# Self-attention of a two-layer decoder: scores by quarters of TensorE's rows, a new order of work, and half of the exponentials by head

### What does this kernel compute?

```python
q, k, v = _rope(x @ wq.T), _rope(x @ wk.T), _rope(x @ wv.T)
wqi, wki, wvi = jnp.split(in_proj_w, 3, axis=0)
bqi, bki, bvi = jnp.split(in_proj_b, 3, axis=0)
qh = (q @ wqi.T + bqi).reshape(b, m, h, hd)
kh = (k @ wki.T + bki).reshape(b, m, h, hd)
vh = (v @ wvi.T + bvi).reshape(b, m, h, hd)
scores = jnp.einsum('bqhd,bkhd->bhqk', qh, kh) / jnp.sqrt(jnp.float32(hd))
scores = jnp.where(causal, scores, jnp.float32(-jnp.inf))
attn = jax.nn.softmax(scores, axis=-1)
o = jnp.einsum('bhqk,bkhd->bqhd', attn, vh).reshape(b, m, d)
return o @ out_w.T + out_b
...
x = _layernorm(x + _L0_attn_ref(x, ...), axis=-1)
```

### What does the change do?

The outputs of the query and key projections are reordered on the host so that each quarter of 32 rows holds two heads. Only two masked copies of the queries are left; VectorE writes them with bias and scale in one instruction for each half. A score matmul contracts the 32 rows of one quarter, and successive ones take different quarters and different banks; the four causal masks go ahead of all of them. The first projection runs two sequences ahead, the store two behind, and x has four buffers. TensorE's order of work is new. In banks 2 and 3 VectorE takes the negated maximum only, and ScalarE takes the exponential from PSUM with it as bias, one head at a time. The rotation's products take one instruction each for q, k and v together.

```diff
-    x = [st.sb(f"x{k}", [ROWS, D]) for k in (0, 1)]
+    x = [st.sb(f"x{k}", [ROWS, D]) for k in range(4)]
...
+    hm = st.sb("hm", [P, 2])
+    hms = st.sb("hms", [P, 2])
...
-    qT = st.sb("qT", [P, KC, ROWS])
     kT = st.sb("kT", [P, KC, ROWS])
-    qm = st.sb("qm", [P, KC, HPC, ROWS])
+    qm = st.sb("qm", [P, KC, 2, ROWS])
...
+    in_prj = prj[:, :, :].rearrange("p w (c n) -> p w c n", c=KC)
+    xT_at = ps_p[:, 1, D:D + KC * ROWS]
...
+                if at.on(2):
+                    need(pool, s["rope_mul"], i + 3)
+                    need(pool, s["v_ps"], i + 2)
                     pool.tensor_tensor(rot[:, :, 0, :], pc[:, :, 0, :], psn[:, :, 1, :], ALU.add)
                     pool.tensor_tensor(rot[:, :, 1, :], pc[:, :, 1, :], psn[:, :, 0, :], ALU.subtract).then_inc(s["rope"], 1)
-
-                    need(pool, s["q_sb"], i + 2)
-                    need(pool, scores[3], i + 1)
-                    for c in range(KC):
-                        done = pool.tensor_tensor(qm[:, c, :, :], qT[:, c, :].unsqueeze(1).to_broadcast([P, HPC, ROWS]),
-                                                  hm[:, :].unsqueeze(2).to_broadcast([P, HPC, ROWS]), ALU.mult)
-                        done.then_inc(s["qm"], 1)
...
-            def bank_scores(j, i):
-
-                if j % 2 == 0:
-                    need(pe, s["qm"], 2 * i + 1 + j // 2)
+            def all_scores(i):
+
+                need(pe, s["q_sb"], i + 1)
                 need(pe, s["k_sb"], i + 1)
-                need(pe, pt_sb[j], i)
-                pe.matmul(ps_s[0:ROWS, j, 0:4 * ROWS], identb[0:ROWS, 0:ROWS], causalb[:, :, :], start=True, stop=False)
+                for j in range(4):
+                    need(pe, pt_sb[j], i)
+                    pe.matmul(ps_s[0:ROWS, j, 0:4 * ROWS], identb[0:ROWS, 0:ROWS], causalb[:, :, :], start=True, stop=False)
                 for g in range(4):
-                    h = 4 * j + g
-                    done = pe.matmul(ps_s[0:ROWS, j, g * ROWS:(g + 1) * ROWS], qm[:, h // HPC, h % HPC, :],
-                                     kT[:, h // HPC, :], start=False, stop=g == 3)
-                done.then_inc(scores[j], 1)
+                    for j in range(4):
+                        done = pe.matmul(ps_s[0:ROWS, j, g * ROWS:(g + 1) * ROWS], qm[32 * j:32 * j + 32, g // 2, g % 2, :],
+                                         kT[32 * j:32 * j + 32, g // 2, :], start=False, stop=g == 3)
+                        if g == 3:
+                            done.then_inc(scores[j], 1)
 
             def bank_transposes(j, i):
 
-                need(pe, shifted[j], i + 1)
+                if j < 2:
+                    need(pe, shifted[j], i + 1)
                 need(pe, probs[j], i + 1)
                 for g in range(4):
                     done = pe.transpose(ps_s[0:ROWS, j, g * ROWS:(g + 1) * ROWS], pr[:, 4 * j + g, :], ident[0:ROWS, 0:ROWS])
                 done.then_inc(pt_ps[j], 1)
 
...
+            def body(at):
+                i = at.i
+                if at.on(0):
+                    all_scores(i)
+                if at.on(-1):
                     need(pe, s["v_sb"], i)
                     need(pe, s["oT2_sb"], i - 1)
                     for j in range(4):
                         need(pe, pt_sb[j], i)
                         for g in range(4):
                             h = 4 * j + g
+                            done = pe.matmul(ps_o[g * VW:(g + 1) * VW, 0, j * ROWS:(j + 1) * ROWS], va[at.slot(-1, 2)][:, h, :], pT[:, h, :],
                                              start=True, stop=True, tile_position=(0, g * VW))
                     done.then_inc(s["o_ps"], 1)
...
+                if at.on(2):
+                    need(pe, x_landed[at.slot(2)], at.landed(2))
+                    need(pe, s["rope_mul"], i + 2)
                     need(pe, s["v_sb"], i + 1)
                     for c in range(KC):
+                        done = pe.transpose(xT_at[:, c * ROWS:(c + 1) * ROWS], x[at.slot(2)][:, c * P:(c + 1) * P], ident[0:ROWS, 0:ROWS])
+                    done.then_inc(s["xT_ps"], 1)
+                if at.on(1):
                     if isinstance(i, int) and i == -1:
                         pe.wait_ge(s["w_in"], 112)
                         pe.wait_ge(s["const"], 2)
...
                                 done = pe.matmul(ps_p[:, 0, (KC * w + m) * ROWS:(KC * w + m + 1) * ROWS], w2[:, w, c, m * P:(m + 1) * P],
                                                  rot[:, w, c, :], start=c == 0, stop=c == KC - 1)
                     done.then_inc(s["qk_ps"], 1)
+                if at.on(-1):
+                    need(pe, s["oT_sb"], i)
+                    need(pe, s["y_sb"], i - 1)
+                    for j in range(4):
+                        done = pe.transpose(ps_o[0:ROWS, 1, j * P:(j + 1) * P], oT[:, j, :], ident[:, :])
+                    done.then_inc(s["otr_ps"], 1)
+                if at.on(0):
+                    bank_transposes(0, i)
+                if at.on(1):
+                    need(pe, s["xT_sb"], min(i + 3, SEQS) if isinstance(i, int) else i + 3)
                     for c in range(KC):
                         done = pe.matmul(ps_p[0:ROWS, 1, 0:D], rot[:, 2, c, :], w2[:, 2, c, :], start=c == 0, stop=c == KC - 1)
                     done.then_inc(s["v_ps"], 1)
+                if at.on(0):
+                    bank_transposes(1, i)
+                if at.on(-1):
+                    need(pe, s["o_sb"], i)
+                    for c in range(KC):
+                        done = pe.transpose(ps_o[:, 0, c * ROWS:(c + 1) * ROWS], o[:, c * P:(c + 1) * P], ident[0:ROWS, 0:ROWS])
+                    done.then_inc(s["oT2_ps"], 1)
+                if at.on(2):
+                    need(pe, s["xT_sb"], i + 3)
+                    need(pe, s["q_sb"], i + 2)
+                    need(pe, s["k_sb"], i + 2)
+                    need(pe, s["v_sb"], i + 2)
+                    for w in range(3):
+                        for m in range(KC):
+                            for c in range(KC):
+                                done = pe.matmul(prj[:, w, m * ROWS:(m + 1) * ROWS], w1[:, w, c, m * P:(m + 1) * P], xT[:, c, :],
+                                                 start=c == 0, stop=c == KC - 1)
+                    done.then_inc(s["prj1"], 1)
+                if at.on(0):
+                    bank_transposes(2, i)
                     bank_transposes(3, i)
+                if at.on(-1):
+                    need(pe, s["oT2_sb"], i)
+                    for c in range(KC):
+                        done = pe.matmul(ps_o[0:ROWS, 1, 0:D], oT2[:, c, :], wo[:, c, :], start=c == 0, stop=c == KC - 1)
+                    done.then_inc(s["y_ps"], 1)
+            pipeline(pe, SEQS, 2, 1, 4, body, ring=4)
...
+            def exponentials_by_head(j, i):
+                need(act, maxed[j], i + 1)
+                need(act, pt_ps[j], i)
+                for g in range(4):
+                    h = 4 * j + g
+                    done = act.activation(pr[:, h, :], ps_s[0:ROWS, j, g * ROWS:(g + 1) * ROWS], ACT.Exp, bias=mx[:, h:h + 1])
+                done.then_inc(probs[j], 1)
 
...
+            def body(at):
+                i = at.i
+                if at.on(-1):
                     need(act, s["o_ps"], i)
                     need(act, s["otr_ps"], i - 1)
                     act.activation(oT[:, :, :], ps_o[:, 0, 0:4 * ROWS].rearrange("p (g n) -> p g n", g=4), ACT.Copy).then_inc(s["oT_sb"], 1)
...
+                if at.on(2):
+                    need(act, s["xT_ps"], i + 3)
+                    need(act, s["prj1"], i + 2)
+                    act.activation(xT[:, :, :], xT_at.rearrange("p (c n) -> p c n", c=KC), ACT.Copy).then_inc(s["xT_sb"], 1)
+                if at.on(0):
                     exponentials(0, i)
                     exponentials(1, i)
...
+                if at.on(1):
                     if isinstance(i, int) and i == -1:
                         act.wait_ge(s["w_in"], 112)
                     need(act, s["q_sb"], i + 2)
...
                     for c in range(KC):
                         done = act.activation(kT[:, c, :], ps_p[:, 0, (KC + c) * ROWS:(KC + c + 1) * ROWS], ACT.Identity, bias=bqk[:, 1, c:c + 1])
                     done.then_inc(s["k_sb"], 1)
...
+                if at.on(0):
+                    copy_transposed(0, i)
+                    copy_transposed(1, i)
+                if at.on(-1):
+                    need(act, s["oT2_ps"], i)
+                    need(act, s["y_ps"], i - 1)
+                    act.activation(oT2[:, :, :], ps_o[:, 0, 0:KC * ROWS].rearrange("p (g n) -> p g n", g=KC), ACT.Copy).then_inc(s["oT2_sb"], 1)
+                if at.on(0):
+                    exponentials_by_head(2, i)
+                    exponentials_by_head(3, i)
                     copy_transposed(2, i)
                     copy_transposed(3, i)
                 if isinstance(i, int) and i == 1:
                     act.wait_ge(fb_in, 32)
```

(122 more changed lines are left out.)

46 lines of the change are left out of this document (1 added, 45 removed).

### What does the profiler show before the change?

One profiled execution on the slowest core, in us unless ns is written; L12 is line 12 of the kernel. 1 busy time (PEld: TensorE's weight loads), 2 busy tenths in 40 slices (PEclk: granted clock), 3 DMA queues, 4 the chain that ended last, 5 costly groups with the idle time before them and its releaser, 6 DMA issues. The chain is left out here.

```text
span 1652.9 us, 37761 instructions
## 1 busy us (share of the span) xinstructions
PE 1333.8 (81%) x11474; PEld 1134.4 (69%) x11475; DVE 979.9 (59%) x3206; ACT 605.4 (37%) x1397; POOL 853.7 (52%) x876
## 2 busy tenths in 40 slices
PE   7999967899998529999999689589989994289930
PEld 6999955788887427878788578469878893156620
DVE  3666654577887444333343378467888893265546
ACT  2343422554553222222222189335444442033310
POOL 3444437677774352676750155566776743112246
PEclk9999986999999759999999899689999997589975
DMA  3000006766766152222200142377666641912223
GB/s 122 17 15 15 15 21 179 181 178 175 184 164 188 33 227 102 102 102 102 102 25 25 31 122 63 90 210 190 179 183 164 171 122 40 373 55 76 78 82 105
DMA packets 123771, 190.30 MB, mean 115 GB/s; under 512 B 36738, under 2 KB 108282, under 8 KB 121082
## 3 DMA queue, kind: packets, MB, share of 16 engines
q1 hardware_dynamic: 102046, 103.82, 21.9%
q10 hardware_dynamic: 12016, 48.18, 10.6%
q0 software_dynamic: 9584, 36.74, 6.4%
HBM read 133.99 MB, written 57.80 MB: 116 GB/s over the span
## 5 line engine op out<-in xcount | busy, mean ns | idle before, releaser
L1041 ACT ACTIVATE xa_pT<-xa_ps_t 121x400 f32<-121x400 f32 (+1 forms) x384 | 180.5, 504 | 195.4 <-PE xa_ps_t L884 190.7
L884 PE MATMUL xa_ps_t<-xa_qs,xa_ks 112*121 112x200 f32 (+1 forms) x768 | 155.9, 308 | 13.7 <-POOL xa_qs L786 11.6
L865 PE MATMUL xa_ps_s<-xa_ks,xa_qs 96*100 96x362 f32 x512 | 136.3, 348 | 25.0 <-DMA xa_qs<-qd 14.2
L786 POOL TENSOR_TENSOR xa_qs<-xa_nzT,xa_w_pick 16x800 fp32r<-16x800 f32 x64 | 98.4, 1537 | 105.6 <-ACT xa_nzT L1029 68.0
L884 PEld LDWEIGHTS xa_ps_t<-xa_qs,xa_ks 112*121 112x121 f32 (+1 forms) x768 | 127.7, 188 | 25.9 <-issue 8.4
L1099 DVE TENSOR_REDUCE xa_nmx<-xa_ps_s 100x2 f32<-100x722 f32 x128 | 115.0, 905 | 41.4 <-PE xa_ps_s L865 40.8
L1107 DVE CUSTOM_DVE_ANT_0 xa_junk<-xa_ps_s,xa_mb 100x361 bf16<-100x361 f32 x256 | 125.4, 529 | 13.9 <-issue 13.7
L1682 DVE TENSOR_TENSOR ff_h<-ff_ps_u,ff_rg 128x512 f32<-128x512 f32 x64 | 44.3, 692 | 117.3 <-PE ff_ps_u L1600 74.6
L1630 PE MATMUL ff_ps_y<-w_split,ff_hT_hi 128*128 x256 | 98.4, 418 | 6.9 <-DVE ff_hT_lo L1686 5.2
L845 POOL DMA_INDIRECT xs<-xa_xo,r_slot x64 | 65.7, 1026 | 69.4 <-DVE r_slot L1200 57.7
L2083 POOL TENSOR_TENSOR ff_rstd<-ff_ve,ff_minus_half 128x1 f32<-128x1 f32 x40 | 30.4, 759 | 135.9 <-DVE ff_ve L2189 135.9
(11 more groups left out here) (316 smaller groups left out, 3914.0 us busy)
## 6 DMA issues: line engine op xcount, KB each, us to landing
xa_ks<-kd ACTq DMA_DIRECT2D x192, 181.0 KB, 3.9
kd<-xa_kp SPq DMA_DIRECT2D x64, 362.0 KB, 3.5
w_raw<-in_ff_w POOLq DMA_DIRECT2D x4, 3072.0 KB, 10.3
xa_ctx<-in_ctxT SPq DMA_DIRECT2D x32, 361.0 KB, 4.3
xa_qs<-qd SPq DMA_DIRECT2D x192, 50.0 KB, 2.2
ff_x<-xs SPq DMA_DIRECT2D x72, 128.0 KB, 2.0
w_first<-in_ff_w POOLq DMA_DIRECT2D x3, 3072.0 KB, 11.1
ys<-ff_y SPq DMA_DIRECT2D x72, 128.0 KB, 1.7
```

The lines of the kernel that those rows point to most:

```text
L786: pool.tensor_tensor(qs[k][rows, h, :, :, :].rearrange("p r g n -> p (r g) n"), nzT[h][rows, :].unsqueeze(1).to_broadcast([ONES, 8, ROWS]) ...
L865: done = pe.matmul(ps_s[0:ROWS, 2 * (p % 2) + r, 0:KEYS_EVEN], qs[at.slot(1)][0:PACK, p // 4, r, p % 4, :], ks[k][0:PACK, p, :], start=Tru ...
L884: done = pe.matmul(ps_t[0:kn, u % 2, g * 2 * ROWS:(g + 1) * 2 * ROWS], ks[k][0:PACK + ONES, 2 * t + g, k0:k0 + kn], qs[at.slot(0)][0:PACK ...
L1041: act.activation(pT[at.slot(0, 2)][0:kn, 4 * t:4 * t + 4, c, :], ps_t[0:kn, u % 2, 0:QUAD].rearrange("p (h n) -> p h n", h=4), ACT.Exp).th ...
```

### How long did it take before?

| what | value |
|---|---|
| three timed runs, median | 1661.0 us (1657.27 to 1663.48) |
| profiled execution: time, span | 1654.6 us, 1652.9 us |
| 100 to 140 us, of 40.00 us: TensorE, VectorE, ScalarE, GpSimd busy | 39.85, 26.52, 16.07, 17.90 us |
| granted clock of TensorE, 100 to 140 us | 1.00 |
| 60 to 220 us, of 160 us: busy times of the eleven groups of TensorE matmuls, added up | 193.5 us |
| 60 to 220 us: TensorE's weight load waits for GpSimd's masked queries, for its rotation | 0.2 us, 3.5 us |
| last TensorE work of the stage, first of the next | ends 235.0 us, starts 246.7 us |

### What happened to the run time?

The edit saved 0.89% of the run time.

The changed kernel takes 1646.68 us (median of 7 runs, 1638.83 to 1649.86), the kernel before 1660.36 us (7 runs). The ratio is 0.9911, with a 95% interval of 0.9887 to 0.9935: 14 us less, where 29 were forecast. The profiled execution of the changed kernel is the median one (span 1645.0 us). That of the kernel before took 1654.6 us (span 1652.9), less than any of its seven timed runs (1657.27 to 1663.48). So the two traces differ by 7.9 us, and some 6 of the 14 us in the medians can't be placed in them.

The account below looks back on a forecast made before the run. The prediction took TensorE to bound the changed stage. From 1661 us it took 34 for overlapping score matmuls and added 5 for waits, giving 1632 us, with a range of 1618 to 1651.

Parts of the forecast that it names:

- TensorE bounds the stage: In the changed stage, TensorE is the limit, busy 39.85 of 40 us; VectorE (26.52) and ScalarE (16.07) have room.
- scores on quarters of its rows overlap: Score matmuls: a record falls from 109 ns towards the value product's 28, saving 34 us, or 2.1 us a step.
- what the other engines add: Changed stage: TensorE may wait for ScalarE's exponentials by head before transposes of banks 2 and 3; 0.3 us a step, 5 in all.
- the deeper pipeline costs little at its ends: Ends of the changed stage: the deeper pipeline was said to cost little there, with no size given.
- the stages behind are untouched: Stages after the changed one: claimed to be untouched, with no time allowed for them in the sum.

### Why was the prediction right or wrong?

The forecast was 1632 us, with a range of 1618 to 1651, and the kernel took 1646.7: in the range, with half of the gain. The steps gave what was forecast, and two terms that the forecast put at little or nothing took about half of it back.

**Right: TensorE bounds the stage, and scores on quarters of its rows overlap.** The forecast took 2.1 us from a step, because four score matmuls on different quarters would overlap as the value product's do. A step went from 13.2 us to 11.21, 15 steps take 29.5 us less, and the scores of a step fill 0.89 us of TensorE instead of 2.8. This overlap is the main cause of the gain: with the same instructions in an order that puts the four matmuls of one quarter behind each other, a step took 12.50 us. That kernel took 1664.3 us, 0.4% more than the kernel before, with the losses told below still in it. The other 0.7 us of a step are there without overlap, most of it because a record of 32 rows takes about 70 ns in turn where one of 128 masked rows took 88. In that order the four matmuls also write one bank; that it is the quarter which counts was not shown by itself. The Trainium skill's "TensorEngine Tiling (Array Packing)", section Key Properties, has tiles working independently, their loads and matmuls in parallel; for the matmuls these traces agree, with 0.96 us for 32 records that take 2.26 us in turn.

**Too large: what the other engines add.** The forecast allowed 0.3 us a step, 5 us in all, for TensorE waiting for eight exponentials by head. In the steady steps it waits for none; only in each of the last two, where no projection stands ahead of those transposes, does it wait, 1.59 and 0.39 us. An exponential of a head takes 0.25 us, where 0.29 was assumed. With the old form of these two banks a step is 11.20 us, and TensorE waits 2.10 and 1.57 us in the last two: the form by head moves time between engines that have it to spare.

That the step came out at the forecast's 11.2 us is in part luck. The forecast started from 13.05 us, the shorter of two distances that alternate, where a step was 13.2; it took 2.1 us off for the scores, which gave 1.9; and its 0.3 us of waits did not come. The three errors nearly cancel.

**Wrong: the deeper pipeline costs little at its ends.** The forecast had no term for it, and it took 6.3 us in the profiled pair. The first scores come 4.3 us later, since a second projection stands ahead of them (some 2 us of this is a lower clock in that one execution), and the way from the last step's opening to the next stage is 1.9 us longer. Of 29.5 us, 23.2 reach cross-attention.

**Wrong: the stages behind are untouched.** Their text is, but the changed stage is longer on TensorE, and so cross-attention's loop over the sequences lies at another place in TensorE's program. At the loop's turn, where the program jumps back, TensorE now pauses twice for 2.8 us, and from the first pause on the granted clock falls to half for part of the stretch (0.74 in the mean of 20 us). The lead falls by 7.7 us there. That it is the place was shown both ways. Moved by 87 instructions that only wait for what has long happened, the changed kernel has no pause and keeps its lead across the turn (24.2 us). It takes 1639.5 us, 0.9878 of the kernel before instead of 0.9911, though the two intervals overlap. Moved by 169, the kernel before gets the pauses, and loses 6.9 us across the turn. In all, the three profiled kernels with the loop at that place pause, and the three with it elsewhere do not. The instruction queue counts it: from 380 to 450 us it moved 3 packets before and 9 after; 1 in the changed kernel with the loop moved, 8 in the kernel before with the loop moved.

The Trainium skill's "Runtime: NRT & Kernel Launch", section Instruction fetch mechanics, says that instructions come in blocks of 256 (16 KiB), and that a taken branch whose target is no longer in the window forces a fetch before execution goes on. The traces agree: 1.31 MB in 80 packets are 16.4 KB each, and two packets are moved in the 15 us that hold the two pauses of 2.8 us, where the kernels without pauses move none at their turn. How many blocks are held, and at which place of the loop the fetch starts, was not tried.

**What stays open.** Some 2 us are lost early in cross-attention and about 4 us at the entry of the experts, where TensorE waited 26.5 us for rows from memory instead of 23.3. This wait goes with the change and not with the loop's place: it is 26.3 to 26.9 us in all four profiled kernels that carry the change, and 23.2 to 23.3 in the two that don't. Why was not tried. Of the forecast's 29 us, 14 were measured; with the loop at a good place it is about 20 (1 - 0.9878 of 1658 us). The ends of the stage and the experts' entry are where the rest was seen to go. Their shares come from single traces, while the changed kernel's times spread over 11 us, and so they are no exact sum.

### What carries over to other kernels?

Matmuls that contract few rows gain when successive ones take different quarters of TensorE's rows and different banks; the order alone was worth 1.3 us in a step of 11.2 here. Before a stage is credited or blamed, look at where its lead is lost: a pause with no releaser at a loop's turn, with more packets in the instruction queue, belonged here to the place of the loop and not to the work that was changed. So judge a change in a long program also with the later code moved by some idle instructions, and size the ends of a pipeline by themselves when it is made deeper.

### What did the runs show that was not expected?

A loop of TensorE that an earlier stage has moved by some tens of instructions cost 0.4 to 0.5% of the whole kernel here, 6.9 to 7.7 us across its turn: 24 more waits were enough to lose the pauses, 87 more instructions as well, and 169 in the kernel before brought them in. The standstill itself is 3.7 to 5.6 us; with it the granted clock falls to half. Score matmuls on 32 rows cost about 70 ns a record even one after another, where those of 128 masked rows cost about 88 (eight of them fill the 0.70 us to the next instruction on TensorE); so a part of the gain, some 0.6 of 2.0 us a step, is there without any overlap.
